# A Mamba block and a two-expert layer on one core: the octet jobs one slot later, ScalarE's and GpSimd's slots in another order

## The chip, the cores and the metric

One core of a Trainium2 chip runs the whole program. The metric is device time in microseconds (us) of one execution; less is better. TensorE (PE) multiplies into PSUM, VectorE (DVE) and ScalarE (ACT) read PSUM, GpSimd (POOL) works between SBUF tiles, and SyncE (SP) issues the DMAs.

## The reference, cut to what matters

```python
xBC, z, A_log = split(u_norm @ W_in.T)                # 16 sequences of 256 tokens, 4352 conv channels
xBC = silu(conv_b + sum(xBC[t-3+w] * conv_w[w] for w in range(4)))
x, B, C = split(xBC)                                  # 32 heads, state 64, head size 8
cs = cumsum(-softplus(A_log))                         # within chunks of 128 tokens
Y  = (C B^T * exp(segsum(A))) x                       # inside a chunk
   + C state * exp(cs)                                # from the chunk before
y  = (Y + D * x) * silu(z);  yn = y * rsqrt(mean(y*y) + eps) * rms_w
x1 = u + layernorm(yn @ W_out)
out = x1 + layernorm(expert_mlp(layernorm(x1)))       # two experts, chosen by token
```

## The kernel before

The 16 sequences are taken in 8 passes of two (512 tokens), and after them the expert layer runs over the same tokens. Each engine has its instructions written out by hand, in the order of 32 **slots** per pass; semaphores alone tie the engines together. Slot n belongs to one 128-row tile of the convolution channels (slots 0 and 1 to two). For its tile PE runs `project` (L913, six matmuls of 512 columns into one of two `p_proj` banks), ScalarE takes the newest of the four taps (`newest_tap`, L1208, with the bias), and VectorE adds the other three (`taps`, L1619). `project` of a tile waits until VectorE has done the last tap of the tile two before, so the three engines run in a ring.

Other work is hung into the slots:

- **Heads.** Head g of the pass is mixed by VectorE in slot g + 11 (`LAG`; L1625). Before that GpSimd subtracts the cumulative sums (L1386) and masks the result (L1390), ScalarE takes the exponential (`decays`, L1244), and PE computes the scores of two heads (L990). Every four slots PE multiplies four mixed heads by x (`mix_quad`, L1006); that frees their `decay` buffers, for which GpSimd's subtractions wait. `LEAD` and `decays_of` say how many slots ahead a head's exponential runs: part of them at a slot's start (`last_heads`), part behind the tap (`early_heads`).
- **Octets.** Eight slots make eight B and C tiles. In slots 1 and 2 of the next eight ScalarE runs their silu (L1217, 128x1024). Then `octet_of` counts octet steps from `NEXT` = 10: steps 0 and 1 transpose B (`BT`, L1027), step 2 forms the chunk's states (`ST`, L1043), step 3 transposes them (`SX`, L1052), step 4 multiplies them by C (`YO`, L1064). One slot after each, `take_octet` copies the result out: ScalarE `b_tok` and `st_x` (L1247), VectorE `states` (L1607) and `y_off` (L1634), and GpSimd adds `y_off` (`add_off`, L1440). Steps of the fourth octet fall into slots 2 to 6 of the next pass (names with "-").
- **Once a pass.** ScalarE's softplus in slot 3 (L1236, L1239), VectorE's `softplus_sum`, PE's cumulative sums in slots 4 and 5 (`CST` L954, `CSK`), the silu of x and of z (L1222, L1230), the squares of the gated y in slot 16 (L1301), `take_off` (L1272) in slots 12 and 24. GpSimd normalizes the block's output in slots 23 to 26 (`pow_of` L1402, `norm_out` L1446, `add_residual` L1407) and the next pass's input in slots 27 to 29 (`norm_apply` L1455), whose transposes PE runs in slot 31.

All short results on PE go through three banks `p_t` in the order of `JOBS`: a job waits until the third job before it has been taken.

The order inside a slot of ScalarE and GpSimd is the order of these lines:

```python
for head in last_heads(n, i) + (early_heads(n, i) if n % QH == 0 else []):   # ScalarE, L1306
    decays(*head)
if n == 3:
    softplus(i)
take_octet(n, i)
```

Of the kernel before, what the change touches and what calls it, by code (L numbers as in the profile page):

```python
# [12 lines left out]
P = 128  # L13
# [40 lines left out]
def slot_jobs(n, first):  # L54
    jobs = ["XH0+", "XH1+"] if n == SLOTS - 1 else [f"ZA{c}" for c in za_blocks(n)]
    q, v, tag = octet_of(n)
    if not (tag and first):
        if v in (0, 1):
            jobs.append(f"BT{q}{v}{tag}")
        if v in (2, 3):  # L60
            jobs.append(f"{'ST' if v == 2 else 'SX'}{q}{tag}")
    if n == NEXT:
        jobs.append("XD")
    if n in X_TOKENS:
        jobs.append(f"XT{X_TOKENS.index(n)}")
# [12 lines left out]

NEXT = LAG - 1
X_TOKENS = (14, 30)  # L80
OUT_JOBS = {15: "YT0-", 17: "OP0-", 18: "YT1-", 20: "OP1-"}
JOBS = {first: sum((slot_jobs(n, first) for n in range(SLOTS)), []) for first in (True, False)}
# [492 lines left out]
def mamba_block(nc, w_hi, w_lo, u_in, xh_hi, xh_lo, w_up, w_down, u, w_tiles, w_za, z_bias, conv_w, conv_b, d_skip, rms_w, w_out, mats, pick, marks, cs_dram, x1_dram, b_up, b_down, w_gate, out):  # L575


    with ExitStack() as ctx:
# [170 lines left out]

        def exp_heads(n, i):  # L750

            return exp_heads(0, i + 1) if n == SLOTS else last_heads(n, i) + early_heads(n, i)

        def quad_at(n, i):

# [153 lines left out]
        def _(pe):  # L909
# [179 lines left out]
            def heads_and_octets(n, i):  # L1089

                now = heads_at(n, i)
                if now and now[0] < PAIRS and now[1] % 2 == 0:
                    scores(*now)
                if i < PAIRS:
                    for c in za_blocks(n)[1:]:
                        project_za(i, c)
                ii, q, v, tag = octet(n, i)
                if v in (0, 1):
                    b_transposes(ii, q, v, i, tag)
                if v == 2:  # L1100
                    chunk_states(ii, q, i, tag)
                if v == 3:
                    state_transposes(ii, q, i, tag)
                if n == NEXT and i < PAIRS:
                    early_transposes(i)
                if n in X_TOKENS:
                    x_transposes(i, X_TOKENS.index(n))
                if v == 4:
                    y_from_state(ii, q, i, tag)
# [77 lines left out]
        def _(act):  # L1187
# [99 lines left out]

            def take_octet(n, i):

                ii, q, v, tag = octet(n - 1, i)  # L1290
                if v in (0, 1):
                    copy_out(b_tok[:, v], take(f"BT{q}{v}{tag}", i)[:])
                if v == 2:
                    copy_out(st_x[:], take(f"ST{q}{tag}", i)[:, 0:2 * P])

            def squares(i):
                wait_taken(act, "YH1-", i + 1)
# [5 lines left out]
            def one_pass(i):  # L1303
                first = i == 0
                for n in range(SLOTS):
                    for head in last_heads(n, i) + (early_heads(n, i) if n % QH == 0 else []):  # L1306
                        decays(*head)
                    if n == 3:
                        softplus(i)
                    take_octet(n, i)  # L1310
                    if n == NEXT + 1:
                        take_early_x(i)
                    if n - 1 in X_TOKENS:
                        take_x(i, X_TOKENS.index(n - 1))
                    if n == 6:
                        take_cs_beyond(i)
                    if n in (12, 24):
                        take_off(i, n // HALF)
                    if n < XT:
                        newest_tap(i, 2 * n)  # L1320
                    newest_tap(i, seq(n), n)
                    for head in early_heads(n, i) if n % QH else []:
                        decays(*head)
                    if n % QT in (1, 2):
                        q, h = (n // QT - 1) % QUADS, n % QT - 1
                        if n > QT or not first:
                            silu_pairs(i if n > QT else i - 1, q, h)
                        if n == QT + 1:
                            silu_x(i)
                        if n == 2 * QT + 2:  # L1330
                            silu_z(i)
# [36 lines left out]
        def _(pool):  # L1368
# [3 lines left out]
            pool.memset(x_dec[:], 0.0).then_inc(s_init, 1)  # L1372
            pool.wait_ge(s_init, 4)

            def decay_exponents(i, g):
# [8 lines left out]
                v = decay[:, g % NL].rearrange("p (c l) -> p c l", c=NBC)  # L1384
                row = cs_rows[:, (i * PIECES + g // 2) % RING, g % 2].rearrange("p (c l) -> p c l", c=NBC)
                pool.tensor_tensor(v, row, cs_tok[:, i % 2, :, g].unsqueeze(2).broadcast_to([P, NBC, P]),  # L1386
                                   ALU.subtract).then_inc(s_sub, 1)
                pool.wait_ge(s_sub, i * SLOTS + g + 1)
                pool.sem_inc(s_held, 1)
                pool.affine_select(out=v, in_=v, compare_op=ALU.is_ge, fill=-1e30, base=0,  # L1390
                                   pattern=[[0, NBC], [1, P]], channel_multiplier=-1).then_inc(s_mask, 1)

            def exponents_at(n, i):

                now = [head for head in exp_heads(n, i) if head[1] % QH == 0]
                soon = [head for head in exp_heads(n + 1, i) if head[1] % QH]
                for head in now + soon:
                    decay_exponents(*head)

            def pow_of(out, src, done, ready, value, i):  # L1400
                pool.wait_ge(ready, value)
# [27 lines left out]

            def add_off(n, i):  # L1430

                ii, q, v, tag = octet(n - 1, i)
                if v == 4:
                    wait_taken(pool, f"YO{q}{tag}", i)
# [23 lines left out]
            def one_pass(i):  # L1458
                first = i == 0
                for n in range(SLOTS):  # L1460
                    exponents_at(n, i)
                    if n == NEXT + 1:
                        x_decayed(i)
                    if n in (12, 13):
                        x_skipped(i, n - 12)
                    add_off(n, i)
                    if not first:
                        if n == 23:
                            pow_of(rstd2[:], ve2[:], s_ln2pow, s_ln2, i * 9, i)
                        if n in (24, 25):  # L1470
                            norm_out(i - 1, n - 24)
                        if n == 26:
                            add_residual(i - 1)
                    if n == 27:
# [20 lines left out]
        def _(dve):  # L1495
# [207 lines left out]
            def one_pass(i):  # L1703
                first = i == 0
                for n in range(SLOTS):
# [7 lines left out]
                    if n < XT:  # L1713
# [2 lines left out]
                        taps(i, m - 1, 2)  # L1716
                        taps(i, m - 1, 1)
                    taps(i, m - 1, 0)
                    if n == SLOTS - 1:
                        take_norm(i)  # L1720
                    taps(i, m, 2)
                    if n and now:
                        mix(*now)
                    taps(i, m, 1)
                    if n == 3:
                        softplus_sum(i)
                    if n == 12 and not first:
                        take_y_half(i - 1, 1, i)
                    if n == 28:
# [115 lines left out]
```

## Time and profile before

| what | value |
|---|---|
| median of 3 runs (lowest to highest) | 1263.66 us (1261.48 to 1264.63) |
| the profiled execution: its own time | 1262.04 us |
| its span in the trace | 1260.2 us |
| the 8 passes | to some 1000 us |
| the expert layer | from some 1030 us to the end |

The profiled execution spent 1.8 us outside its span. A pass is read from one first tap of ScalarE's (`xT`) to the next. In a timeline the square bracket is the idle time of that engine just ahead of the instruction, and the operation that ended it.

### The profile page before, as it was taken

What the parts mean: (1) busy time and instruction counts of PE and PEld (TensorE: products, weight loads), DVE (VectorE), ACT (ScalarE), POOL (GpSimd) and SP (SyncE); (2) the same over time, 40 slices, a digit from 0 to 9 for tenths busy, and PEclk for the clock granted to TensorE, in tenths of its full rate; (3) what the DMA queues carried; (4) which work ended last, traced back from release to release, by engine and by line L of the source; (5) the groups of instructions that cost most, each with busy time, mean ns of one, the idle gap of its engine ahead of it and who ended that gap; (6) DMA issues with size and microseconds to landing.
All of it is one profiled execution on the core that took longest, in us unless ns stands there. A gap on an engine that the chain in (4) does not pass through costs nothing.

```text
span 1260.2 us, 24759 instructions
## 1 busy us (share of the span) xinstructions
PE 1071.9 (85%) x9264; PEld 841.8 (67%) x9264; DVE 1020.0 (81%) x1889; ACT 784.0 (62%) x1166; POOL 743.0 (59%) x800
## 2 busy tenths in 40 slices
PE   3798889888888888888888888888888789999996
PEld 3566666666666666666666666666666568899995
DVE  7888889888988898789878988889888754776564
ACT  3576676666666666667667666666676662554452
POOL 1167446754685559455936593659365826667765
PEclk9899999999999999899999999999999888999998
DMA  5222123222321332123212221223222431113111
GB/s 206 78 85 68 68 87 109 68 68 95 117 68 54 104 108 80 55 95 102 85 51 96 100 84 62 101 85 104 72 86 70 137 91 35 50 51 89 62 35 50
DMA packets 53415, 104.29 MB, mean 83 GB/s; under 512 B 4656, under 2 KB 35760, under 8 KB 52784
## 3 DMA queue, kind: packets, MB, share of 16 engines
q1 hardware_dynamic: 53296, 102.71, 24.4%
q8 instruction: 74, 1.21, 0.4%
q14 instruction: 45, 0.37, 0.1%
HBM read 93.78 MB, written 8.91 MB: 81 GB/s over the span
## 4 chain that ended last, share of the span: by engine, by line
PE 29%; ACT 23%; POOL 20%; DVE 14%; issue 10%; DMA 2%; POOLq 0%; SPq 0%; ACTq 0%; DVEq 0%
PE p_proj L913 7%; POOL decay L1386 7%; ACT bc L1217 6%; PE p_proj L269 6%; DVE bc L1619 6%; ACT bc L1208 5%; POOL decay L1390 4%; PE p_g L269 3%; POOL u_norm L1446 3%; PE p_g L990 3%; ACT L1217 2%; ACT L1244 2%; PE p_t L269 2%; POOL u_norm L1455 2%; ACT b_tok L1247 2%
## 5 line engine op out<-in xcount | busy, mean ns | idle before, releaser
L1619 DVE SCALAR_TENSOR_TENSOR bc<-p_proj,cw,bc 128x510 f32<-128x510 f32 (+2 forms) x768 | 561.0, 740 | 120.4 <-ACT bc L1208 113.8
L1386 POOL TENSOR_TENSOR decay<-cs_rows,cs_tok 128x512 f32<-128x512 f32 x256 | 269.7, 1054 | 208.8 <-PE p_y L1006 165.0
L1208 ACT ACTIVATE bc<-p_proj,cb,cw 128x512 f32<-128x512 f32 x256 | 197.5, 771 | 157.9 <-PE p_proj L913 157.9
L913 PE MATMUL p_proj<-xh_hi,w_hi 128*128 128x512 f32 x544 | 244.0, 449 | 59.2 <-DVE bc L1619 42.5
L1244 ACT ACTIVATE decay<-decay 128x512 f32<-128x512 f32 x256 | 158.8, 627 | 146.5 <-POOL decay L1390 144.9
L913 PE MATMUL p_proj<-xh_hi,w_lo 128*128 128x512 f32 x544 | 217.6, 400 | 0.0
L913 PE MATMUL p_proj<-xh_lo,w_hi 128*128 128x512 f32 x544 | 217.4, 400 | 0.0
L1390 POOL TENSOR_SCALAR_AFFINE_SELECT decay<-decay 128x512 f32<-128x512 f32 x256 | 164.5, 642 | 59.6 <-POOL decay L1386 59.6
L1625 DVE TENSOR_TENSOR decay<-p_g,decay 128x512 f32<-128x512 f32 x256 | 174.2, 681 | 12.9 <-PE p_g L990 12.8
L913 PEld LDWEIGHTS p_proj<-xh_hi,w_hi 128*128 128x128 f32 x544 | 103.7, 191 | 121.0 <-DVE bc L1619 69.7
L990 PEld LDWEIGHTS p_g<-bc 64*128 64x128 f32 x2048 | 128.4, 191 | 79.1 <-issue 78.8
L990 PE MATMUL p_g<-bc 64*128 64x128 f32 x2048 | 152.0, 288 | 32.7 <-DVE decay L1625 32.4
L1217 ACT ACTIVATE bc<-bc 128x1024 f32<-128x1024 f32 x128 | 127.9, 1049 | 0.4
L913 PEld LDWEIGHTS p_proj<-xh_hi,w_lo 128*128 128x128 f32 x544 | 104.3, 192 | 24.9
L913 PEld LDWEIGHTS p_proj<-xh_lo,w_hi 128*128 128x128 f32 x544 | 104.7, 193 | 12.4
L1440 POOL TENSOR_TENSOR xd<-xd,y_off 128x256 f32<-128x256 f32 x32 | 23.5, 734 | 94.4 <-DVE y_off L1634 94.4
L477 DVE TENSOR_TENSOR w_lo<-xT,w_hi 128x512 fp32r<-128x512 f32 x64 | 48.8, 762 | 34.0 <-ACT w_hi L363 33.8
L1006 PE MATMUL p_y<-decay,x_pad 128*32 128x128 f32 x2048 | 69.4, 276 | 0.0
L1027 PE MATMUL p_t<-mats_sb,bc 128*128 128x128 f32 x256 | 43.3, 294 | 23.7 <-ACT bc L1217 23.7
L358 ACT ACTIVATE xT<-p_proj,bu 128x512 f32<-128x512 f32 x64 | 44.1, 688 | 31.0 <-PE p_proj L269 28.4
L1006 PEld LDWEIGHTS p_y<-decay,x_pad 128*32 128x32 f32 x2048 | 52.2, 110 | 10.0 <-issue 6.7
L1027 PEld LDWEIGHTS p_t<-mats_sb,bc 128*128 128x128 f32 x256 | 28.4, 146 | 40.6 <-issue 21.2
(168 smaller groups left out, 2042.1 us busy)
## 6 DMA issues: line engine op xcount, KB each, us to landing
cs_rows<-sums SPq DMA_DIRECT2D x128, 512.0 KB, 3.7
bc<-w_tiles SPq DMA_DIRECT2D x4, 1088.0 KB, 8.5
x_in<-u SPq DMA_DIRECT2D x8, 512.0 KB, 5.2
z_raw<-u SPq DMA_DIRECT2D x8, 512.0 KB, 4.0
x_dram<-u_norm SPq DMA_DIRECT2D x8, 512.0 KB, 3.3
x_in<-x_dram SPq DMA_DIRECT2D x8, 512.0 KB, 4.3
bc<-x_dram SPq DMA_DIRECT2D x8, 512.0 KB, 4.9
out<-bc SPq DMA_DIRECT2D x7, 512.0 KB, 3.2
```

The lines of the kernel that those rows point to most:

```text
L269: r = nc.tensor.matmul(out_, x, y, start=(first and m == 0), stop=(last and m == 2))
L913: r = nc.tensor.matmul(out, x, y, start=(k == 0 and m == 0), stop=(last and m == 2))
L990: r = nc.tensor.matmul(p_g[e][:, c * P:(c + 1) * P], bc[rows, tb, c * P:(c + 1) * P], bc[rows, tb + 1, c * P:(c + 1) * P], start=True, sto ...
L1006: r = nc.tensor.matmul(p_y[32 * k:32 * (k + 1), c * P:(c + 1) * P], x_pad[:, at:at + 32], decay[:, (QUAD * t + k) % NL, c * P:(c + 1) * P] ...
L1027: r = nc.tensor.transpose(t[:, (2 * j + b) * P:(2 * j + b + 1) * P], bc[:, tb, 2 * b * P:(2 * b + 1) * P], ident)
L1208: nc.scalar.activation(dst, p_proj[m % 2][:], ACT.Identity, bias=cb[:, m:m + 1], scale=cw[:, m, TAPS - 1:TAPS]).then_inc(s_tap3, 1)
L1217: nc.scalar.activation(v, v, ACT.Silu).then_inc(s_silu, 1)
L1244: nc.scalar.activation(decay[:, g % NL], decay[:, g % NL], ACT.Exp).then_inc(s_exp, 1)
L1386: pool.tensor_tensor(v, row, cs_tok[:, i % 2, :, g].unsqueeze(2).broadcast_to([P, NBC, P]), ALU.subtract).then_inc(s_sub, 1)
L1390: pool.affine_select(out=v, in_=v, compare_op=ALU.is_ge, fill=-1e30, base=0, pattern=[[0, NBC], [1, P]], channel_multiplier=-1).then_inc(s ...
L1619: nc.vector.scalar_tensor_tensor(out=d3[:, :, shift:], in0=src[:, :, :SEQ - shift], scalar=cw[:, m, w:w + 1], in1=d3[:, :, shift:], op0=AL ...
L1625: nc.vector.tensor_tensor(decay[:, g % NL], p_g[g % 2][:], decay[:, g % NL], ALU.mult).then_inc(s_m, 1)
```

## The change

`NEXT` becomes 11, so every octet step and its taking stand one slot later on all engines; the transposes of x stay in slot 10 under a name of their own, `XD_SLOT`. ScalarE's `newest_tap` comes first in slots 3, 11, 19 and 27, ahead of copies and softplus; in slots 0, 8, 16 and 24 the early exponential goes behind the tap; the silu of x goes ahead of the pairs', that of z into slot 19, the second `take_off` into slot 25. GpSimd subtracts for all heads of a slot before it masks any, takes most heads one slot sooner, and its `norm_out` and `add_residual` stand one slot sooner, `norm_out` ahead of `add_off`. `softplus_sum` moves to slot 4.

```diff
-    if n == NEXT:
+    if n == XD_SLOT:
         jobs.append("XD")
...
-NEXT = LAG - 1
+NEXT = LAG
+XD_SLOT = LAG - 1
...
-            return exp_heads(0, i + 1) if n == SLOTS else last_heads(n, i) + early_heads(n, i)
+            return exp_heads(n - SLOTS, i + 1) if n >= SLOTS else last_heads(n, i) + early_heads(n, i)
...
+        def octet_behind(n, i):
+
+            body = i if n else i - 1
+            ii, q, v, tag = octet(n - 1 if n else SLOTS - 1, body) if body >= 0 else (None,) * 4
+            return body, ii, q, v, tag
...
             def one_pass(i):
                 first = i == 0
                 for n in range(SLOTS):
-                    for head in last_heads(n, i) + (early_heads(n, i) if n % QH == 0 else []):
+                    for head in last_heads(n, i):
                         decays(*head)
-                    if n == 3:
-                        softplus(i)
+                    tap_first = n % QT == 3
+                    if tap_first:
+                        newest_tap(i, seq(n), n)
+                    if n == 2 * QT + 3:
+                        silu_z(i)
                     take_octet(n, i)
...
+                    if n == 3:
+                        softplus(i)
...
-                    if n in (12, 24):
+                    if n in (12, 25):
                         take_off(i, n // HALF)
...
-                    newest_tap(i, seq(n), n)
-                    for head in early_heads(n, i) if n % QH else []:
+                    if not tap_first:
+                        newest_tap(i, seq(n), n)
+                    for head in early_heads(n, i):
                         decays(*head)
+                    if n == QT + 1:
+                        silu_x(i)
...
                 now = [head for head in exp_heads(n, i) if head[1] % QH == 0]
-                soon = [head for head in exp_heads(n + 1, i) if head[1] % QH]
+                soon = [head for head in exp_heads(n + 1, i) if head[1] % QH == 1]
+                soon += [head for head in exp_heads(n + 2, i) if head[1] % QH > 1]
                 for head in now + soon:
-                    decay_exponents(*head)
+                    exponent(*head)
+                for head in now + soon:
+                    causal(*head)
...
-                    add_off(n, i)
                     if not first:
                         if n == 23:
                             pow_of(rstd2[:], ve2[:], s_ln2pow, s_ln2, i * 9, i)
-                        if n in (24, 25):
-                            norm_out(i - 1, n - 24)
-                        if n == 26:
+                        if n in (23, 24):
+                            norm_out(i - 1, n - 23)
+                        if n == 25:
                             add_residual(i - 1)
+                    add_off(n, i)
...
+                    if n == 4:
+                        softplus_sum(i)
...
-                    if n == 3:
-                        softplus_sum(i)
```

ScalarE from the second silu pair of slot 2 to the tap of slot 4, before (L1208 is the tap, L1247 `b_tok` a copy of a `BT`, L1236 and L1239 softplus, L1244 the exponential):

```order
L1217 ACTIVATE bc<-bc 128x1024 x2
L1236 ACT_TABLE_LOAD
L1236 ACTIVATE a_abs<-a_abs 128x128
L1239 ACT_TABLE_LOAD
L1239 ACTIVATE a_abs<-a_abs 128x128
L1247 ACTIVATE b_tok<-p_t 128x512
L1208 ACTIVATE bc<-p_proj,cb,cw 128x512
L1244 ACT_TABLE_LOAD
L1244 ACTIVATE decay<-decay 128x512
L1247 ACTIVATE b_tok<-p_t 128x512
L1208 ACTIVATE bc<-p_proj,cb,cw 128x512
```

and in the changed program, whose lines stand 7 lower on this engine (L1215 the tap, L1254 a copy, L1243 and L1246 softplus, L1251 the exponential, the last row the tap of slot 4):

```order
L1224 ACTIVATE bc<-bc 128x1024 x2
L1215 ACTIVATE bc<-p_proj,cb,cw 128x512
L1243 ACT_TABLE_LOAD
L1243 ACTIVATE a_abs<-a_abs 128x128
L1246 ACT_TABLE_LOAD
L1246 ACTIVATE a_abs<-a_abs 128x128
L1251 ACT_TABLE_LOAD
L1251 ACTIVATE decay<-decay 128x512
L1254 ACTIVATE b_tok<-p_t 128x512
L1215 ACTIVATE bc<-p_proj,cb,cw 128x512
```

The tap of slot 3 moved ahead of softplus, and one copy instead of two stands between softplus and the tap of slot 4. The table loads are as many as before.

GpSimd in slots 23 to 26, before (L1440 `add_off`, L1402 the power -1/2, L1386 and L1390 a head's subtraction and mask, L1446 `norm_out`, L1407 `add_residual`):

```order
L1440 TENSOR_TENSOR xd<-xd,y_off 128x2x128
L1402 TENSOR_TENSOR rstd<-ve,mhalf 128x4
L1386 TENSOR_TENSOR decay<-cs_rows,cs_tok 128x512
L1390 AFFINE_SELECT decay<-decay 128x512
L1386 TENSOR_TENSOR decay<-cs_rows,cs_tok 128x512
L1390 AFFINE_SELECT decay<-decay 128x512
L1446 TENSOR_SCALAR u_norm<-u_norm,mv,rstd 128x256 x4
L1407 TENSOR_TENSOR u_norm<-u_norm,z_raw 128x1024
```

and now (L1458, L1420, L1399, L1405, L1464, L1425 are the same operations):

```order
L1420 TENSOR_TENSOR rstd<-ve,mhalf 128x4
L1464 TENSOR_SCALAR u_norm<-u_norm,mv,rstd 128x256 x2
L1399 TENSOR_TENSOR decay<-cs_rows,cs_tok 128x512 x2
L1405 AFFINE_SELECT decay<-decay 128x512 x2
L1464 TENSOR_SCALAR u_norm<-u_norm,mv,rstd 128x256 x2
L1458 TENSOR_TENSOR xd<-xd,y_off 128x2x128
L1425 TENSOR_TENSOR u_norm<-u_norm,z_raw 128x1024
```

The first half of `norm_out` moved ahead of the subtractions of heads 16 and 17, the two subtractions now stand ahead of both masks, and `add_off` moved behind the second half.

TensorE from the `YO` of the first octet in slot 14 to the quad of slot 16, before (L913 `project` of slot 15, L990 scores, L1075 transposes of the gated y, L1006 the quad):

```order
L1064 MATMUL p_t<-bc,states 64x128 x8
L913 MATMUL p_proj<-xh_hi,w_hi 128x512
L913 MATMUL p_proj<-xh_lo,w_hi 128x512
L913 MATMUL p_proj<-xh_hi,w_lo 128x512
L913 MATMUL p_proj<-xh_hi,w_hi 128x512
L913 MATMUL p_proj<-xh_lo,w_hi 128x512
L913 MATMUL p_proj<-xh_hi,w_lo 128x512
L990 MATMUL p_g<-bc 128x128 x8
L1075 MATMUL p_t<-mats_sb,y_sum 128x128 x4
L1006 MATMUL p_y<-decay,x_pad 32x128 x16
```

and now, from the last matmul of slot 15's `project` (L1071 `YO`, L1082, L1013):

```order
L920 MATMUL p_proj<-xh_hi,w_lo 128x512
L997 MATMUL p_g<-bc 128x128 x8
L1071 MATMUL p_t<-bc,states 64x128 x8
L1082 MATMUL p_t<-mats_sb,y_sum 128x128 x4
L1013 MATMUL p_y<-decay,x_pad 32x128 x16
```

`YO`, which stood ahead of slot 15's `project`, now stands behind its scores and ahead of the quad. The same holds for slots 7, 23 and 31.

## Rows read from the trace of the kernel before

**Rows 1.** The page, part 1: busy us (share of the span) and instructions.

```profile
PE 1071.9 (85%) x9264; PEld 841.8 (67%) x9264; DVE 1020.0 (81%) x1889; ACT 784.0 (62%) x1166; POOL 743.0 (59%) x800
```

**Rows 2.** Stretches of one pass each: us, busy by engine, granted clock, DMA.

```profile
136.49:260.78 124.29, 107.31 (x983) 80.82 (x982) 107.71 (x192) 83.05 (x124) 74.74 (x86) 0.97 0.25 84
383.40:505.90 122.50, 104.66 (x983) 78.85 (x982) 107.32 (x191) 82.92 (x125) 74.74 (x86) 1.00 0.26 85
505.90:631.04 125.14, 107.47 (x983) 80.63 (x983) 107.38 (x191) 83.03 (x124) 74.77 (x86) 0.97 0.25 84
631.04:755.60 124.56, 106.59 (x985) 80.15 (x985) 107.77 (x191) 82.93 (x125) 74.78 (x86) 0.99 0.24 84
```

**Rows 3.** Timeline of VectorE, pass from 383.40: start, length, operation, idle before.

```profile
384.17 2.31 DVE L1619 SCALAR_TENSOR_TENSOR xT<-p_proj,cw,xT 128x510 f32<-128x510 f32 x3 [0.54 <-ACT xT L1208]
...
402.36 0.75 DVE L1619 SCALAR_TENSOR_TENSOR bc<-p_proj,cw,bc 128x510 f32<-128x510 f32 x1 [3.50 <-ACT bc L1208]
...
412.38 0.75 DVE L1619 SCALAR_TENSOR_TENSOR bc<-p_proj,cw,bc 128x510 f32<-128x510 f32 x1 [0.36 <-ACT bc L1208]
...
419.67 0.75 DVE L1619 SCALAR_TENSOR_TENSOR bc<-p_proj,cw,bc 128x510 f32<-128x510 f32 x1 [1.10 <-ACT bc L1208]
...
426.48 0.75 DVE L1619 SCALAR_TENSOR_TENSOR bc<-p_proj,cw,bc 128x510 f32<-128x510 f32 x1 [1.34 <-ACT bc L1208]
...
448.17 0.75 DVE L1619 SCALAR_TENSOR_TENSOR bc<-p_proj,cw,bc 128x510 f32<-128x510 f32 x1 [1.09 <-ACT bc L1208]
...
466.04 0.75 DVE L1619 SCALAR_TENSOR_TENSOR bc<-p_proj,cw,bc 128x510 f32<-128x510 f32 x1 [0.65 <-ACT bc L1208]
...
478.09 0.75 DVE L1619 SCALAR_TENSOR_TENSOR bc<-p_proj,cw,bc 128x510 f32<-128x510 f32 x1 [1.68 <-ACT bc L1208]
```

**Rows 4.** Timeline of ScalarE, slots 3 and 4 of that pass.

```profile
397.95 1.28 ACT L1236 ACT_TABLE_LOAD   x1
...
401.08 0.58 ACT L1247 ACTIVATE b_tok<-p_t 128x512 f32<-128x512 f32 x1
401.56 0.77 ACT L1208 ACTIVATE bc<-p_proj,cb,cw 128x512 f32<-128x512 f32 x1
402.34 1.28 ACT L1244 ACT_TABLE_LOAD   x1
403.64 0.63 ACT L1244 ACTIVATE decay<-decay 128x512 f32<-128x512 f32 x1
...
404.65 0.77 ACT L1208 ACTIVATE bc<-p_proj,cb,cw 128x512 f32<-128x512 f32 x1
```

**Rows 5.** Timeline of TensorE, slots 4, 6 and 25 of that pass.

```profile
404.90 0.64 PE L1043 MATMUL p_t<-b_tok,x_dec 128*32 128x128 f32 x16 [2.98 <-ACT b_tok L1247]
...
411.40 1.09 PE L1064 MATMUL p_t<-bc,states 128*64 128x128 f32 x16
...
479.58 1.16 PE L990 MATMUL p_g<-bc 64*128 64x128 f32 x16 [1.48 <-DVE decay L1625]
```

**Rows 6.** Stretches around slots 3 to 5, of two passes.

```profile
402.80:409.30 6.50, 4.40 (x50) 3.58 (x50) 6.07 (x11) 4.63 (x8) 4.72 (x6) 1.00 0.03 8
525.30:531.80 6.50, 4.40 (x28) 3.51 (x29) 5.74 (x10) 3.51 (x6) 4.72 (x6) 0.59 0.02 5
```

**Rows 7.** Timeline of GpSimd, slots 23 to 29 of the pass from 383.40.

```profile
472.80 0.73 POOL L1440 TENSOR_TENSOR xd<-xd,y_off 128x256 f32<-128x256 f32 x1 [5.52 <-DVE y_off L1634]
473.48 1.04 POOL L1402 TENSOR_TENSOR rstd<-ve,mhalf 128x4 f32<-128x4 f32 x1
474.50 1.05 POOL L1386 TENSOR_TENSOR decay<-cs_rows,cs_tok 128x512 f32<-128x512 f32 x1
...
478.29 4.84 POOL L1446 TENSOR_SCALAR u_norm<-u_norm,mv,rstd 128x256 f32<-128x256 f32 x4
...
494.68 2.42 POOL L1455 TENSOR_SCALAR u_norm<-x_in,mv,rstd 128x256 f32<-128x256 f32 x2
```

**Rows 8.** Timeline of ScalarE, slot 25 of that pass.

```profile
478.87 0.76 ACT L1208 ACTIVATE bc<-p_proj,cb,cw 128x512 f32<-128x512 f32 x1
```

More of the change, by code:

```diff
@@ L1103, in heads_and_octets @@
                     state_transposes(ii, q, i, tag)
-                if n == NEXT and i < PAIRS:
+                if n == XD_SLOT and i < PAIRS:
                     early_transposes(i)
@@ L1288, in take_octet @@
             def take_octet(n, i):
-                ii, q, v, tag = octet(n - 1, i)
+                body, ii, q, v, tag = octet_behind(n, i)
                 if v in (0, 1):
-                    copy_out(b_tok[:, v], take(f"BT{q}{v}{tag}", i)[:])
+                    copy_out(b_tok[:, v], take(f"BT{q}{v}{tag}", body)[:])
                 if v == 2:
-                    copy_out(st_x[:], take(f"ST{q}{tag}", i)[:, 0:2 * P])
+                    copy_out(st_x[:], take(f"ST{q}{tag}", body)[:, 0:2 * P])
             def squares(i):
@@ L1305, in one_pass @@
                 for n in range(SLOTS):
-                    for head in last_heads(n, i) + (early_heads(n, i) if n % QH == 0 else []):
+                    for head in last_heads(n, i):
                         decays(*head)
-                    if n == 3:
-                        softplus(i)
+                    tap_first = n % QT == 3
[3 more added lines that the diff above has]
+                        silu_z(i)
                     take_octet(n, i)
-                    if n == NEXT + 1:
+                    if n == XD_SLOT + 1:
                         take_early_x(i)
@@ L1327, in one_pass @@
                             silu_pairs(i if n > QT else i - 1, q, h)
[L1328 to L1331, printed above, removed]
                     if not first and n == 2 * QT:
@@ L1373, in _, with decay_view, exponent @@
             pool.wait_ge(s_init, 4)
-            def decay_exponents(i, g):
+            def decay_view(g):
+                return decay[:, g % NL].rearrange("p (c l) -> p c l", c=NBC)
+            def exponent(i, g):
                 if g % 2 == 0:
@@ L1383, in decay_exponents, with causal @@
                     pool.wait_ge(s_y, i * NQUAD + g // QUAD - 1)
-                v = decay[:, g % NL].rearrange("p (c l) -> p c l", c=NBC)
                 row = cs_rows[:, (i * PIECES + g // 2) % RING, g % 2].rearrange("p (c l) -> p c l", c=NBC)
-                pool.tensor_tensor(v, row, cs_tok[:, i % 2, :, g].unsqueeze(2).broadcast_to([P, NBC, P]),
+                pool.tensor_tensor(decay_view(g), row, cs_tok[:, i % 2, :, g].unsqueeze(2).broadcast_to([P, NBC, P]),
                                    ALU.subtract).then_inc(s_sub, 1)
+            def causal(i, g):
                 pool.wait_ge(s_sub, i * SLOTS + g + 1)
                 pool.sem_inc(s_held, 1)
-                pool.affine_select(out=v, in_=v, compare_op=ALU.is_ge, fill=-1e30, base=0,
+                pool.affine_select(out=decay_view(g), in_=decay_view(g), compare_op=ALU.is_ge, fill=-1e30, base=0,
                                    pattern=[[0, NBC], [1, P]], channel_multiplier=-1).then_inc(s_mask, 1)
@@ L1430, in add_off @@
             def add_off(n, i):
-                ii, q, v, tag = octet(n - 1, i)
+                body, ii, q, v, tag = octet_behind(n, i)
                 if v == 4:
-                    wait_taken(pool, f"YO{q}{tag}", i)
+                    wait_taken(pool, f"YO{q}{tag}", body)
                     if q % 2 == 0:
@@ L1461, in one_pass @@
                     exponents_at(n, i)
-                    if n == NEXT + 1:
+                    if n == XD_SLOT + 1:
                         x_decayed(i)
@@ L1677, in take_octet @@
             def take_octet(n, i):
-                ii, q, v, tag = octet(n - 1, i)
+                body, ii, q, v, tag = octet_behind(n, i)
                 if v == 3:
-                    take_states(ii, q, i, tag)
+                    take_states(ii, q, body, tag)
                 if v == 4:
-                    take_y_off(ii, q, i, tag)
+                    take_y_off(ii, q, body, tag)
             def takes(n, i):
```

## The prediction

> **What bounds the kernel now.** I read the page's engine shares first, then stretches of one pass, then VectorE's timeline, then ScalarE's, TensorE's and GpSimd's at the places where VectorE stands still. No engine is full: TensorE is busy for 85% of the span, VectorE for 81%, ScalarE for 62%, GpSimd for 59% [rows 1]. Inside a pass VectorE comes nearest: 107.32 us of 122.50 [rows 2]. TensorE's share there is no larger, and its busy time is of pipelined matmuls. So a pass is what VectorE has to do and some 15 us in which it stands, and I count the change by those gaps. Nearly every gap ends with ScalarE's tap [rows 3]: 3.50 us in slot 3, 0.36 in slot 6, 1.10 in slot 8, 1.34 in slot 10, 1.09 in slot 16, 0.65 in slot 21, 1.68 in slot 24, 0.54 at the pass's start. GpSimd waits long, but for buffers, and is mostly ahead.
>
> The passes are not equal: 122.50 us at a granted clock of 1.00, but 124.29, 125.14 and 124.56 at 0.97 to 0.99 [rows 2]. The difference lies behind slot 3: TensorE stood for 2.98 us there [rows 5], and in one pass the stretch behind it ran at a granted clock of 1.00, in another at 0.59, so mostly at the lower level [rows 6].
>
> **The change, part by part.** "Ahead" is by how much VectorE reaches the first of its three taps of a slot earlier than before, in a pass at full clock.
>
> *Slots 2 to 8.* ScalarE works here without a gap [rows 4]. From 397.95 to 401.08 it runs softplus (3.13 us), then a copy (0.48), the tap of slot 3 (0.78), a table load and the exponential of head 26, a second copy, and the tap of slot 4 at 404.65. Now the tap of slot 3 starts at 397.95, 3.6 us sooner, and the gap of 3.50 goes. But what follows is the same work less one copy: 397.95 + 0.79 + 3.13 + 0.1 (the load now follows softplus) + 1.30 + 0.53 + 0.48 = 404.3. The tap of slot 4 gains only 0.35 us. VectorE, done with slot 3 by 401, waits for it there: the long gap moves one slot on. What does gain is TensorE. It no longer waits 2.98 us for the copy ahead of `ST` [rows 5]; the cumulative sums start behind `softplus_sum` at about 402.4, and `project` of slot 5 three us earlier. The later gaps of 0.36 and 1.10 us, the latter also because the tap of slot 8 no longer waits for an exponential, mostly close: by slot 8 VectorE is bound by its own work from 405.1 on. Ahead: 0.35 + 0.36 + 1.10, and 0.2 of small gaps, less 0.3 for new ones, 1.7 us.
>
> *Slots 9 to 12.* The quad of slot 8 comes 0.6 sooner. Subtracting twice before masking delays the first exponential by about 0.8 and brings the second 0.2 sooner, and it is the second that stands ahead of slot 9's tap; that is one us sooner. The four pair silus, the table load and the silu of x fill ScalarE as before, so the gap of 1.34 in slot 10 grows to some 2.3. Slot 11's tap stands ahead of its copies, slot 12's behind one copy less. Ahead at slot 12: 1.7 - 0.25 = 1.45 us.
>
> *Slots 13 to 22.* Moved `states` and `y_off` cost VectorE what they did. `YO` (1.09 us [rows 5]) now stands on TensorE between the scores and the quad of slot 16, so the quad, and with it the subtraction of head 8, comes 0.5 later, net of an earlier `project`. The tap of slot 16 is freed of the exponential; its gap of 1.09 falls to 0.4. But the exponential and the squares then stand ahead of slot 17's tap, which comes 0.6 later. The copy of `BT` leaves the way of slot 19's tap, and `ST` that of slot 21's `project`: its 0.65 goes. Together 0, bounds -1.0 (the 0.6 is kept, and more) and +1.7 (both gaps close).
>
> *Slots 23 to 30.* The tap of slot 24 stood behind an exponential and `take_off`; freed of them, it gains up to 1.68 less what `YO` adds ahead of the quad, 1.0. Against that GpSimd now runs the power at 473.48 [rows 7], or 1.3 sooner without `add_off`, and then half of `norm_out`, 4.84 / 2 = 2.42 us, ahead of heads 16 and 17. The second mask comes about 0.7 later than before, and `take_off` (0.3) stands behind it, so slot 25's tap, at 478.87 before [rows 8], is one us late, and the silus behind it pass that on to slot 26. By slot 28, where ScalarE had slack, it is made good. Together 0, bounds +1.7 and -1.7 (the half of `norm_out` less `add_off`'s 0.7, never recovered).
>
> *Slot 31 and 0.* The first tap no longer stands behind head 24's exponential: its 0.54 us goes. GpSimd's input norm, whose second half ended at 497.1 [rows 7], ends 2.1 us later, as one more head stands before it; by the rows its transposes can then still start within 0.4 us of before. +0.5, bounds -2 and +0.54.
>
> So 1.45 + 0 + 0 + 0.5 = 1.95 us in each of seven passes, 13.7; the first pass, which has no older octet, and the drain behind the last one at nothing, bounds 2 us either way. To this the clock: 1.8 + 2.6 + 2.1 = 6.5 us over 122.50 in three passes [rows 2], which go if TensorE's idle of 2.98 us goes; by the sum its longest is then about 1.5, an idle that a pass at a granted clock of 1.00 has too, 1.48 before slot 25's scores [rows 5]. Sum 20.2 us off 1262.04, the profiled execution's own time (1.8 us outside its span): 1241.8. The median of the runs is 1.6 above that execution, so **1243.4 us**.
>
> [...]
>
> **Rivals.**
>
> *The stall is paid out in full.* If the tap of slot 4 is not tied to the copies and loads as I think, slots 3 to 8 give 3.5 + 0.36 + 1.10 instead of 1.7: 4.5 us or more in each of eight passes, 1262 - 36 = 1226, median 1228. For it: the tap itself moves by 3.6 us. Against: ScalarE has no gap in slots 3 and 4 [rows 4].
>
> *The clock still falls.* VectorE's gap now lies in slot 4, and TensorE may stand as long a little later. Then only 13.7 are gained: 1250.
>
> *The waits only move.* What I call made good in slots 17 and 25 (0.6 + 1.05 per pass) is not, and the clock falls as before: 7 x (1.95 - 1.65) = 2, so 1262.
>
> *Slower: GpSimd sets the pass's end.* From `norm_out` to the input norm GpSimd has no gap: before from 472.80 to past the pass's end [rows 7]. If the chain to the input norm's second half comes not 2.1 but 5 us later (the power waits for VectorE's statistics, head 20 for its quad in slot 28, the norm for the store), slot 31's transposes, `project` of slot 0 and all behind come 3 us late in each pass. It decides from 2.5 us past before: then the loss eats the 1.95. At 5 us it is 7 x (3 - 1.95) = 7.4 more than before, without the clock's gain: 1271. Against: GpSimd stands for 5.52 us ahead of slot 23 [rows 7], from which it can start sooner.
>
> **How the numbers follow.** My forecast has a chance of 0.52, the stall in full 0.14, the clock 0.12, moved waits 0.10, GpSimd 0.12. The predicted time is the forecast's, 1243. Its own bounds (per pass 0.3 to 3.8, the clock 0 to 6.5) give about 1228 to 1262; the range is 1227 to 1262, which leaves out the slower rival and the ends. A measurement of this kernel tells some 0.3%, 3.8 us, from no change, so faster is below 1259.9 and slower above 1267.5. Faster: 0.50 + 0.14 + 0.12 = 0.76; the same: 0.13, the moved waits and a rest of the forecast; slower: 0.11.
>
> **What would show it.** Right: passes of about 120.5 us and all alike; the 3.50 gap of VectorE replaced by one of 2 to 3 us a slot later; no TensorE idle of 2.98 ahead of `ST`, and a granted clock of 1.00 behind slot 3; the tap of slot 24 ahead of its exponential, that of slot 25 one us after it was due; the first tap of a pass with no gap. Wrong: a gap in slot 31 or 0 that ends with the input norm; passes still of two lengths; a tap of slot 4 that comes three us sooner.

## The result, and the profile after

The change made the kernel slower: 1277.89 us (median of 4, 1275.02 to 1280.01) against 1264.14 us of the kernel before beside it, a ratio of 1.0109 with a 95% interval of 1.0081 to 1.0136. The forecast was 1243. The profiled execution took 1277.51 us, its span is 1275.6.

The page, part 1 (busy us, share of the span, instructions), and then stretches of one pass each, in the columns of [rows 2]:

```profile
PE 1074.6 (84%) x9264; PEld 850.7 (67%) x9264; DVE 1024.4 (80%) x1889; ACT 784.6 (62%) x1166; POOL 735.2 (58%) x800
```

```profile
264.96:391.37 126.41, 107.11 (x985) 81.17 (x984) 107.83 (x190) 83.06 (x124) 73.78 (x86) 0.97 0.26 83
391.37:517.14 125.77, 106.44 (x984) 80.74 (x983) 107.75 (x190) 83.06 (x124) 74.36 (x86) 0.98 0.27 84
517.14:643.22 126.08, 106.94 (x984) 81.44 (x984) 107.92 (x190) 83.06 (x123) 73.67 (x86) 0.97 0.24 83
```

The work is the same; the passes are alike now, as forecast, but at 126 us and not at 120.5. From the first pass's start to the eighth's the changed kernel loses 16.9 us (872.26 against 855.38), behind that it gains 1.9. VectorE's timeline of the pass from 391.37, which answers to [rows 3], says where (the last row is the next pass's first):

```profile
392.18 2.31 DVE L1637 SCALAR_TENSOR_TENSOR xT<-p_proj,cw,xT 128x510 f32<-128x510 f32 x3 [1.95 <-ACT xT L1215]
...
412.97 0.75 DVE L1637 SCALAR_TENSOR_TENSOR bc<-p_proj,cw,bc 128x510 f32<-128x510 f32 x1 [2.39 <-ACT bc L1215]
...
492.35 0.75 DVE L1637 SCALAR_TENSOR_TENSOR bc<-p_proj,cw,bc 128x510 f32<-128x510 f32 x1 [1.20 <-ACT bc L1215]
499.68 0.75 DVE L1637 SCALAR_TENSOR_TENSOR bc<-p_proj,cw,bc 128x510 f32<-128x510 f32 x1 [1.85 <-ACT bc L1215]
...
511.09 0.69 DVE L1578 TENSOR_TENSOR xh_lo<-p_t,xh_hi 128x512 fp32r<-128x512 f32 x1
...
514.39 0.68 DVE L1643 TENSOR_TENSOR decay<-p_g,decay 128x512 f32<-128x512 f32 x1
514.98 0.41 DVE L1652 TENSOR_TENSOR y_off<-p_t,e_off 128x256 f32<-128x256 f32 x1
517.95 2.31 DVE L1637 SCALAR_TENSOR_TENSOR xT<-p_proj,cw,xT 128x510 f32<-128x510 f32 x3 [2.55 <-ACT xT L1215]
```

The 3.50 us of slot 3 are gone and 2.39 stand in slot 4. Slot 26 has a new gap of 1.20, slot 28 one of 1.85 where it had 0.99, and the largest new ones are the 1.95 to 2.55 us ahead of each pass's first taps from the second pass on, where there were at most 0.9. TensorE at that place:

```profile
507.64 0.60 PE L932 MATMUL p_t<-mats_sb,u_norm 128*128 128x128 f32 x4
508.42 0.66 PE L932 MATMUL p_t<-mats_sb,u_norm 128*128 128x128 f32 x4 [0.18 <-DVE states L1625]
509.00 1.16 PE L997 MATMUL p_g<-bc 64*128 64x128 f32 x16
510.10 1.09 PE L1071 MATMUL p_t<-bc,states 128*64 128x128 f32 x16
511.12 1.08 PE L1013 MATMUL p_y<-decay,x_pad 128*32 128x128 f32 x32
512.13 0.50 PE L920 MATMUL p_proj<-xh_hi,w_hi 128*128 128x512 f32 x1
...
512.70 0.40 PE L920 MATMUL p_proj<-xh_hi,w_lo 128*128 128x512 f32 x1
515.45 0.71 PE L920 MATMUL p_proj<-xh_hi,w_hi 128*128 128x512 f32 x1 [2.36 <-DVE y_off L1652]
```

`project` of slot 0 stops between its first three matmuls and its last three, for 2.36 us, until VectorE has taken `y_off`. The same idle of 2.35 to 2.37 us, with the same releaser, stands at all seven pass boundaries. The matmuls don't read `y_off`: their operand `xh_lo` was ready at 511.78. They wait for a number. A take is the read of a TensorE result out of its bank; each take of VectorE's adds one to a counter. `project` asks, for half k of the input, that this counter has reached a value:

```python
pe.wait_ge(s_tdone["dve"], taken_before("dve", i) + k + 1 - KT)   # KT = 2 halves
```

`taken_before` counts all of VectorE's takes up to the pass's end. Before the change the last two were the two halves of the input, so the second-last sufficed for half 0 and the last for half 1. With the octets one slot later the third octet's `YO` falls into slot 31, behind the input's transposes, and its take into slot 0 of the next pass, behind two mixes and three taps (511.70 to 514.98). It is now the last of the count, so half 1 waits for it (and half 0 for both halves of the input).

Three stretches, around slots 3 to 5 as in [rows 6], behind an idle of 1.87 us ahead of slot 27's `project` (its rows stand below), and at the next pass's start:

```profile
409.67:416.17 6.50, 5.02 (x53) 3.62 (x51) 3.90 (x7) 5.43 (x9) 5.51 (x7) 1.00 0.01 3
490.00:498.00 8.00, 6.69 (x62) 5.05 (x63) 6.52 (x10) 7.28 (x9) 7.07 (x7) 0.79 0.61 193
517.14:521.14 4.00, 4.00 (x20) 3.64 (x20) 2.33 (x4) 1.68 (x3) 2.47 (x4) 0.77 0.49 162
```

```profile
491.21 0.49 PE L920 MATMUL p_proj<-xh_hi,w_hi 128*128 128x512 f32 x1 [1.87 <-DVE bc L1637]
...
493.85 1.74 PE L997 MATMUL p_g<-bc 64*128 64x128 f32 x16
```

Behind slot 3 the granted clock is 1.00 in every pass. It falls in slot 27 instead (scores of 1.74 us, 1.16 at the upper level), and, behind the false wait, at the start of four of the seven passes (0.73 to 0.77 over 4 us; 1.00 in the other three).

### The profile page after: what moved, and what is told of

Same layout as the page of the kernel before. It is cut to its first block, busy times and chain, and to the rows that moved or that the text cites. A ratio compares the mean times of both kernels' runs of the same rounds, so it can differ in the third digit from the quotient of the medians.

```text
span 1275.6 us, 24759 instructions
## 1 busy us (share of the span) xinstructions
PE 1074.6 (84%) x9264; PEld 850.7 (67%) x9264; DVE 1024.4 (80%) x1889; ACT 784.6 (62%) x1166; POOL 735.2 (58%) x800
## 4 chain that ended last, share of the span: by engine, by line
PE 37%; ACT 21%; DVE 20%; issue 13%; POOL 7%; DMA 1%; POOLq 0%; ACTq 0%; SPq 0%; DVEq 0%
PE p_proj L920 10%; DVE bc L1637 8%; ACT bc L1215 7%; PE p_proj L270 6%; PE p_g L997 6%; ACT bc L1224 5%; DVE decay L1643 4%; PE p_y L1013 3%; PE p_g L270 3%; PE p_t L270 2%; ACT L1224 2%; POOL decay L1399 2%; ACT decay L1251 2%; PE p_t L920 2%; PE p_t L1034 1%
## 5 line engine op out<-in xcount | busy, mean ns | idle before, releaser
L1399 POOL TENSOR_TENSOR decay<-cs_rows,cs_tok 128x512 f32<-128x512 f32 x256 | 268.3, 1058 | 336.8 <-PE p_y L1013 292.5
L1215 ACT ACTIVATE bc<-p_proj,cb,cw 128x512 f32<-128x512 f32 x256 | 197.7, 772 | 232.9 <-PE p_proj L920 231.3
L920 PE MATMUL p_proj<-xh_hi,w_hi 128*128 128x512 f32 x544 | 243.7, 448 | 102.6 <-DVE bc L1637 73.8
L920 PE MATMUL p_proj<-xh_lo,w_hi 128*128 128x512 f32 x544 | 218.3, 401 | 0.0
L997 PEld LDWEIGHTS p_g<-bc 64*128 64x128 f32 x2048 | 134.1, 197 | 102.3 <-issue 70.1
L997 PE MATMUL p_g<-bc 64*128 64x128 f32 x2048 | 156.5, 294 | 52.9 <-DVE decay L1643 52.7
L1405 POOL TENSOR_SCALAR_AFFINE_SELECT decay<-decay 128x512 f32<-128x512 f32 x256 | 159.6, 635 | 30.8 <-POOL decay L1399 30.8
L1251 ACT ACTIVATE decay<-decay 128x512 f32<-128x512 f32 x256 | 155.7, 624 | 23.7 <-POOL decay L1405 23.1
L1013 PE MATMUL p_y<-decay,x_pad 128*32 128x128 f32 x2048 | 71.2, 281 | 0.0
L1013 PEld LDWEIGHTS p_y<-decay,x_pad 128*32 128x32 f32 x2048 | 53.4, 112 | 11.8 <-issue 9.3
L270 PE MATMUL p_proj<-xh_hi,w_hi 128*128 128x512 f32 x128 | 53.8, 421 | 1.2 <-ACT xT L359 1.2
L1420 POOL TENSOR_TENSOR rstd<-ve,mhalf 128x4 f32<-128x4 f32 x17 | 17.6, 1035 | 61.8 <-DVE ve L1693 58.4
L270 PE MATMUL p_proj<-xh_lo,w_hi 128*128 128x512 f32 x128 | 50.9, 397 | 0.0
```

The costliest lines, as they stand in the source:

```text
L270: r = nc.tensor.matmul(out_, x, y, start=(first and m == 0), stop=(last and m == 2))
L920: r = nc.tensor.matmul(out, x, y, start=(k == 0 and m == 0), stop=(last and m == 2))
L997: r = nc.tensor.matmul(p_g[e][:, c * P:(c + 1) * P], bc[rows, tb, c * P:(c + 1) * P], bc[rows, tb + 1, c * P:(c + 1) * P], start=True, sto ...
L1013: r = nc.tensor.matmul(p_y[32 * k:32 * (k + 1), c * P:(c + 1) * P], x_pad[:, at:at + 32], decay[:, (QUAD * t + k) % NL, c * P:(c + 1) * P] ...
L1215: nc.scalar.activation(dst, p_proj[m % 2][:], ACT.Identity, bias=cb[:, m:m + 1], scale=cw[:, m, TAPS - 1:TAPS]).then_inc(s_tap3, 1)
L1251: nc.scalar.activation(decay[:, g % NL], decay[:, g % NL], ACT.Exp).then_inc(s_exp, 1)
```

## The experiments

Two theories: the count costs the pass's start (some 2.4 us in seven passes), and the half of `norm_out` ahead of heads 16 and 17 costs slots 25 to 28. The rivals were that GpSimd's late input norm or `YO`'s own 1.09 us set the pass's end.

| kernel | median us | ratio to before, 95% interval |
|---|---|---|
| exact wait | 1254.83 | 0.9936 [0.9922, 0.9950] |
| output norm put back | 1269.67 | 1.0051 [1.0038, 1.0065] |
| both | 1254.82 | 0.9936 [0.9924, 0.9949] |
| octets alone | 1282.91 | 1.0159 [1.0139, 1.0180] |
| octets alone, exact wait | 1264.16 | 1.0002 [0.9990, 1.0014] |
| ScalarE's order alone | 1283.05 | 1.0148 [1.0133, 1.0163] |
| GpSimd's order alone | 1304.72 | 1.0320 [1.0301, 1.0338] |
| both, and input norm in one piece | 1240.71 | 0.9816 [0.9800, 0.9832] |
| exact wait, GpSimd as before | 1254.66 | 0.9921 [0.9904, 0.9939] |
| exact wait, input norm in one piece | 1252.97 | 0.9907 [0.9890, 0.9924] |
| fastest, softplus first again | 1253.99 | 0.9916 [0.9898, 0.9933] |
| exact wait, GpSimd as before, input norm in one piece | 1276.28 | 1.0087 [1.0066, 1.0108] |

**Exact wait.** In the changed kernel:

```diff
-                        pe.wait_ge(s_tdone["dve"], taken_before("dve", i) + k + 1 - KT)
+                        pe.wait_ge(s_tdone["dve"], taken_before("dve", i) + k + 1 - KT - (1 if i else 0))
```

> The changed kernel; only the wait ahead of each half of the pass's first project counts one take of VectorE less in passes 1 to 7, so that it asks for the two halves of the normalized input and no longer for the third octet's y_off. Theory (false wait): TensorE's idle of 2.36 us in the middle of that project, which ended with y_off in all seven passes, is the loss; it goes, VectorE's gap ahead of the first taps falls from 1.95 to 2.55 us to under 0.4, passes are some 2.4 us shorter, and the time is 1277.9 - 7 x 2.4 = 1261, between 1256 and 1264. Rival (GpSimd's input norm, which ends 2.26 us later, or YO's 1.09 us ahead of the quad of slot 0, sets the pass's end): the gap stays over 1.2 us, and the time is over 1270.

1254.83, 23 us less than the change, 9 less than before and a little under the range expected. VectorE goes from `y_off` into the first taps with no gap:

```profile
504.39 0.41 DVE L1652 TENSOR_TENSOR y_off<-p_t,e_off 128x256 f32<-128x256 f32 x1
504.72 2.30 DVE L1637 SCALAR_TENSOR_TENSOR xT<-p_proj,cw,xT 128x510 f32<-128x510 f32 x3
```

Neither the input norm nor `YO` set the pass's end. The seven gaps of the changed kernel sum to 15.7 us. ScalarE shows more of the loss, in its last tap of a pass and the first of the next, before the change, with it, and with the exact wait:

```profile
500.04 0.77 ACT L1208 ACTIVATE bc<-p_proj,cb,cw 128x512 f32<-128x512 f32 x1
505.89 0.76 ACT L1208 ACTIVATE xT<-p_proj,cb,cw 128x512 f32<-128x512 f32 x1
```

```profile
507.92 0.78 ACT L1215 ACTIVATE bc<-p_proj,cb,cw 128x512 f32<-128x512 f32 x1 [1.16 <-PE p_proj L920]
517.14 0.78 ACT L1215 ACTIVATE xT<-p_proj,cb,cw 128x512 f32<-128x512 f32 x1 [7.27 <-PE p_proj L920]
```

```profile
497.32 0.78 ACT L1215 ACTIVATE bc<-p_proj,cb,cw 128x512 f32<-128x512 f32 x1 [1.14 <-PE p_proj L920]
503.31 0.78 ACT L1215 ACTIVATE xT<-p_proj,cb,cw 128x512 f32<-128x512 f32 x1 [4.02 <-PE p_proj L920]
```

At the seven boundaries this takes 8.61 to 9.22 us with the change and 5.97 to 6.00 with the exact wait, 20.5 us less in all. The clock at the passes' starts is 1.00 in all seven.

**Output norm put back**, in the changed kernel, and then **both edits**:

```diff
+                    add_off(n, i)
                     if not first:
...
-                        if n in (23, 24):
-                            norm_out(i - 1, n - 23)
-                        if n == 25:
+                        if n in (24, 25):
+                            norm_out(i - 1, n - 24)
+                        if n == 26:
                             add_residual(i - 1)
-                    add_off(n, i)
```

> The changed kernel; only GpSimd's norm_out, add_residual and add_off stand as before the change (add_off first, norm_out in slots 24 and 25, add_residual in 26). Theory (two losses): half of norm_out ahead of heads 16 and 17 delays slot 25's tap, TensorE then idles 1.87 us ahead of slot 27's project and its clock falls to 0.55 to 0.63 in a stretch of 4 us of every pass; with the norm back the tap of slot 25 gains some 1.5 us, the clock stays at 1.00 there, passes are 2 us shorter, and the time is 1277.9 - 14 = 1264, between 1260 and 1269; the gap at the pass's start, which y_off sets, stays. Rival (nothing lies on those slots, as the false wait takes up what they give): 1276 to 1280, the gap at the pass's start longer by what slots 25 to 28 gain.

> Both edits, the exact wait and GpSimd's norm as before the change. Theory (the two losses add): 1277.9 - 17 - 14 = 1247, between 1240 and 1254. Rival (with the false wait gone the input norm on GpSimd is next and takes the gain): within 4 us of the exact wait alone.

Alone it gives 8 us, less than expected: slot 25's tap comes 0.9 us sooner and slot 28's 1.5, the clock stays at 1.00 there, and the gap of 1.95 at the pass's start stays. With the exact wait it gives nothing more, as the rival had it. By slot 31 ScalarE's tap is then 1.6 us ahead of the kernel before, and the pass's end takes it back. GpSimd, TensorE and VectorE there (pass from 384.47):

```profile
495.80 2.06 POOL L1399 TENSOR_TENSOR decay<-cs_rows,cs_tok 128x512 f32<-128x512 f32 x2
497.81 1.23 POOL L1405 TENSOR_SCALAR_AFFINE_SELECT decay<-decay 128x512 f32<-128x512 f32 x2
499.02 2.43 POOL L1473 TENSOR_SCALAR u_norm<-x_in,mv,rstd 128x256 f32<-128x256 f32 x2
```

```profile
501.51 1.09 PE L932 MATMUL p_t<-mats_sb,u_norm 128*128 128x128 f32 x8 [2.10 <-POOL u_norm L1473]
```

```profile
502.27 0.69 DVE L1576 CAST xh_hi<-p_t 128x512 fp32r<-128x512 f32 x1 [1.54 <-PE p_t L932]
```

Two heads stand between the halves of the input norm, the transposes wait 2.10 us for the second half and VectorE 1.54 for them.

**Both, and the input norm in one piece**, ahead of those two heads:

```diff
-                    if n in (28, 29):
-                        norm_apply(i + 1, i, (0, 1) if n == 28 else (2, 3))
+                    if n == 28:
+                        norm_apply(i + 1, i, range(NBC))
```

> The changed kernel with the exact wait and norm_out as before the change, and both halves of the input norm in slot 28, ahead of the two heads that stood between them (3.3 us of GpSimd). Theory (there the transposes of the next input wait 2.10 us for the input norm's second half and VectorE 1.54 us for them, which is what ate the gain of slots 25 to 31): the wait goes, passes are 1.4 us shorter, 1254.8 - 7 x 1.5 = 1244, between 1240 and 1250. Rival (the store of the output, for which the input norm waits, or the two later heads take its place): over 1251.

1240.71, 1.8% below the kernel before and the fastest of all. The passes:

```profile
377.08:498.41 121.33, 104.23 (x985) 79.32 (x984) 107.88 (x191) 83.18 (x123) 73.75 (x86) 1.00 0.26 86
498.41:619.40 120.99, 104.20 (x985) 79.38 (x984) 107.87 (x191) 83.17 (x124) 73.74 (x86) 1.00 0.26 87
```

The transposes no longer wait for the norm, and the clock is 1.00 in both; in the first of these passes TensorE's longest idle is 1.56 us.

**One piece with `norm_out` left where the change has it:**

> The changed kernel with the exact wait and both halves of the input norm in slot 28, norm_out left where the change puts it (half of it ahead of heads 16 and 17). Theory (in this order the transposes of the next input wait for no norm, so nothing is gained at the pass's end, and slots 25 to 28 keep TensorE's idle of 1.87 us and the lower clock behind it): 1254, between 1250 and 1258. Rival (it is the input norm alone that counts): under 1246.

1252.97: the input norm was not what held that order; slots 25 to 28 were. The two losses on GpSimd hide each other, and each edit is worth little without the other.

**The change's parts, each alone on the kernel before.** The octets are the lines of `NEXT`, `XD_SLOT`, `octet_behind` and `take_off`; ScalarE's part includes `softplus_sum`.

> The kernel before with the octets one slot later and nothing else of the change (take_off in slot 25, the transposes of x stay). Theory: the false wait comes with this part alone, TensorE idles some 2.4 us in the middle of the first project of a pass, which ends with y_off, and the time is that of the kernel before + 7 x 2.0 = 1278, between 1270 and 1284. Rival (the wait comes from GpSimd's or ScalarE's new order): no idle of over 1 us there, and within 5 us of the kernel before.

> The kernel before with the octets one slot later (as in the octets alone) and the exact wait of the pass's first project. Theory: the false wait is 1.95 us of VectorE's gap in seven passes, the rest of the octets' loss (slot 31's tap 3.4 us late) is real, so 1282.9 - 7 x 1.95 = 1269, between 1265 and 1273. Rival (the false wait is all that the octets cost): 1264, within 4 us of the kernel before.

With its own line numbers the octets alone show the same 2.36 us:

```profile
519.36 0.50 PE L920 MATMUL p_proj<-xh_hi,w_hi 128*128 128x512 f32 x1 [2.36 <-DVE y_off L1641]
```

and with the exact wait the kernel is as fast as before, so the rival of the second text holds: all 19 us that the later octets cost come with the count, more than its gaps alone.

> The kernel before with ScalarE's new order alone (tap first in slots 3, 11, 19, 27, softplus behind the copies and softplus_sum in slot 4, early exponential behind the tap, the silu of x behind slot 9's tap, that of z in slot 19); octets and GpSimd as before. Theory (ScalarE's order is what gains, 3 us by slot 8 in the changed kernel against the octets alone): TensorE's 2.98 us of idle ahead of ST goes, the clock does not fall behind slot 3, and the time is 1264 - 6 - 8 x 1 = 1250, between 1243 and 1257. Rival (the copies need the octets' extra slot): within 4 us of the kernel before, with an idle of TensorE of over 2 us in slots 3 to 5.

> The kernel before with GpSimd's new order alone (both subtractions ahead of the masks, heads sooner, norm_out in slots 23 and 24 ahead of add_off); octets and ScalarE as before. Theory (half of norm_out ahead of heads 16 and 17 costs slot 25's tap 0.7 us and, through TensorE's idle, the clock): slower by 1 us a pass or so, 1272, between 1266 and 1278. Rival (an earlier output norm only gives slack): within 4 us of the kernel before.

Both expectations missed. ScalarE's order alone is 19 us slower. Without the octets' extra slot, slot 3's copies still stand ahead of `ST` (2.98 us of idle as before), and the silu of x (1.06 us), now ahead of the pairs', and slot 9's tap, 2.8 us later than before, delay the pairs' transposes in slot 10 (an idle of 2.74 us, where there were 0.81):

```profile
411.88 1.08 PE L1043 MATMUL p_t<-b_tok,x_dec 128*32 128x128 f32 x16 [2.98 <-ACT b_tok L1247]
434.48 0.63 PE L1027 MATMUL p_t<-mats_sb,bc 128*128 128x128 f32 x4 [2.74 <-ACT bc L1217]
```

These are readings of the trace; no run takes them apart.

GpSimd's order alone is 41 us slower. Half of `norm_out` again stands ahead of heads 16 and 17, and on ScalarE the tap of slot 24 still stands behind head 16's exponential, so it waits for the mask, and VectorE for it:

```profile
494.11 0.63 ACT L1244 ACTIVATE decay<-decay 128x512 f32<-128x512 f32 x1 [6.31 <-POOL decay L1394]
...
494.95 0.76 ACT L1208 ACTIVATE bc<-p_proj,cb,cw 128x512 f32<-128x512 f32 x1
```

```profile
495.74 0.75 DVE L1626 SCALAR_TENSOR_TENSOR bc<-p_proj,cw,bc 128x510 f32<-128x510 f32 x1 [4.70 <-ACT bc L1208]
```

**GpSimd wholly as before the change**, with the exact wait (octets and ScalarE new); and the same with the input norm in one piece:

> The changed kernel with the exact wait and with GpSimd's whole order as before the change (each head subtracted and masked by itself, heads one slot later, norm_out in slots 24 and 25, add_off first). Theory (octets and ScalarE's order carry the gain; only one head, not two, then stands between the halves of the input norm): the input norm's second half ends some 1.9 us sooner than with the norm alone put back, and the time is 1254.8 - 7 x 1.2 = 1246, between 1240 and 1252. Rival (ScalarE's taps now stand behind masks that come later, as in ScalarE's order alone, which was 19 us slower than before): over 1258.

> The changed kernel with the exact wait, GpSimd's whole order as before the change, but both halves of the input norm in slot 28. Theory (subtracting for all heads of a slot ahead of the masks, and a slot sooner, brings nothing of its own): within 4 us of 1240.7. Rival (ScalarE's order needs the earlier heads): over 1250.

The first met neither text. In the pass from 382.87 an exponential ahead of slot 9's tap waits for its mask, and the tap comes 1.15 us later than in the kernel with both edits. Behind an idle of 1.94 us TensorE's next scores then run at the lower level (2.08 us, 1.16 at the upper one):

```profile
420.19 0.63 ACT L1251 ACTIVATE decay<-decay 128x512 f32<-128x512 f32 x1 [1.06 <-POOL decay L1405]
```

```profile
427.94 2.08 PE L997 MATMUL p_g<-bc 64*128 64x128 f32 x16 [1.94 <-DVE decay L1641]
```

So slot 12's tap comes at 51.04 us of the pass, against 48.38, and the pass's end gives most of it back. In the second the theory fell. One piece of 4.84 us ahead of heads that come just in time leaves ScalarE's copies behind their exponentials, and TensorE waits for one:

```profile
504.45 0.66 PE L1059 MATMUL p_t<-mats_sb,st_x 128*128 128x128 f32 x2 [2.92 <-ACT st_x L1254]
```

So GpSimd's new order of the heads (subtractions first, most heads a slot sooner) is worth some 35 us to the fastest kernel (1276.28 against 1240.71).

**Softplus ahead of slot 3's copy and tap again**, in the fastest kernel:

```diff
+                    if n == 3:
+                        softplus(i)
-                    tap_first = n % QT == 3
+                    tap_first = n % QT == 3 and n > 3
```

and `softplus_sum` in slot 3, and no softplus behind the copies.

> The fastest so far (exact wait, norm_out as before, input norm in one piece) with softplus ahead of slot 3's copy and tap again and softplus_sum in slot 3: that part of the change undone. Theory (the stall of slot 3 moves to slot 4 only in part, and TensorE's idle of 2 to 3 us in slots 3 to 5 costs the clock in some passes): 8 x 0.7 + 6 = 12 us slower, 1252, between 1246 and 1258. Rival (the waits only move): within 3 us of 1240.7.

1253.99, as the theory had it: TensorE idles 2.39 us ahead of the cumulative sums, and the passes are 122 and 123.4 us in turn. In the 6.5 us behind slot 3 the granted clock is 1.00 in the shorter ones and 0.74 to 0.79 in the longer.

```profile
402.18 1.03 PE L961 MATMUL p_t<-mats_sb,sp 128*32 128x128 f32 x8 [2.39 <-DVE sp L1609]
```

## Why the prediction was wrong

*Slots 2 to 8: right in kind, too large.* The gap moved to slot 4, 2.39 us (2 to 3 forecast); the 2.98 ahead of `ST` went; VectorE's first tap of slot 8 starts 35.18 us into the pass (426.55 less 391.37) against 36.30 (419.67 less 383.37), 1.1 ahead and not 1.7. In the fastest kernel softplus behind slot 3's tap is worth 13 us.

*Slots 9 to 22.* Slot 10's gap is 1.78 (2.3 forecast), slot 21's is gone. By ScalarE's taps the lead is 0.9 us at slot 12 and 0.6 at slot 22, where 1.45 was kept. Slots 9 to 12 cost the 0.25 forecast; the rest of the miss is the smaller lead of slot 8, and 0.2 us in slots 13 to 22.

*Slots 23 to 30: failed in its last sentence.* GpSimd's rows answer to [rows 7]:

```profile
479.80 1.04 POOL L1420 TENSOR_TENSOR rstd<-ve,mhalf 128x4 f32<-128x4 f32 x1 [5.39 <-DVE ve L1693]
481.06 2.44 POOL L1464 TENSOR_SCALAR u_norm<-u_norm,mv,rstd 128x256 f32<-128x256 f32 x2 [0.22 <-POOL rstd L1420]
483.46 2.05 POOL L1399 TENSOR_TENSOR decay<-cs_rows,cs_tok 128x512 f32<-128x512 f32 x2
485.48 1.23 POOL L1405 TENSOR_SCALAR_AFFINE_SELECT decay<-decay 128x512 f32<-128x512 f32 x2
...
504.90 2.43 POOL L1473 TENSOR_SCALAR u_norm<-x_in,mv,rstd 128x256 f32<-128x256 f32 x2
```

VectorE's slot 24 is 1.25 us ahead, and slot 25's tap 0.7 late (one forecast), behind the two masks. But "by slot 28 it is made good" did not hold: TensorE idles 1.87 us ahead of slot 27, its clock falls, and slot 28's tap is 1.2 us later than before. The term's bound of 1.7 took that in; slot 31's slack took it back to 0.1 ahead.

*Slot 31 and 0: the step that failed.* The prediction gave it +0.5, bounds -2 and +0.54, and looked at the input norm alone; by the rows of ScalarE above it measured -2.8 to -3.4 at the boundaries. The norm's part nearly held: its second half ends 2.2 us later (2.1 forecast), and the transposes start 0.7 later (0.4 at most forecast). What it left out is who waits for the moved `y_off`: from ScalarE's last tap of a pass to the next pass's first there are 9.22 us, where there were 5.85. From 0.1 ahead that makes the pass 3.25 us longer than the one of 122.52. The prediction had put `YO` behind the scores in slot 31 and priced its 1.09 us on TensorE, but never asked whose count its take enters. The exact wait, one number on one line, gives 23 us.

*The bounds.* Added up, the four terms and their bounds reach from 3.25 us lost to 5.39 won per pass. The range took 0.3 to 3.8 and gives no reason. The mean loss of 2.4 us per pass (16.9 in seven) lies inside the terms' bounds.

*The clock.* Behind slot 3 it stayed at 1.00, as forecast. How much of the 6.5 us that gave, this kernel does not show, as the clock fell in slot 27 and at four starts instead: the mean of the profile is 0.97, no higher than before (0.98).

*The rivals.* The one with the right sign (GpSimd's input norm, 1271) had a chance of 0.12 and was near in size by another mechanism. Its own mechanism exists, but only where slots 25 to 28 run on time: in the two kernels with the output norm put back, where TensorE waits 2.1 us for the norm's second half.

## What to carry to other kernels

Where a wait counts events, each event that is moved across a boundary of the count changes what every waiter on it waits for. So of a moved step list the places where the semaphore it raises is compared, not only the readers of its result; a waiter named in the profile with an operand that it doesn't read is such a count. And a reordering over several engines can't be priced by parts: here each part alone cost 19 to 41 us, and two edits on GpSimd each gave under 4 us without the other and 14 together.

## What the runs showed of the hardware

An idle of 1.87 to 1.90 us on TensorE ahead of slot 27 was followed by a lower granted clock (0.55 to 0.63 in a stretch of 4 us) in all six full passes of the changed kernel, and in five of six with the exact wait. An idle of 2.36 us at a pass's end was followed by 1.00 at three of the seven starts and by 0.73 to 0.77 at the other four, and 2.98 by 1.00 in the pass of [rows 5]. So the length of one idle does not tell: the prediction's bar (an idle of 1.48 us is free, so 1.5 is) left open that 1.9 us might cost more often than 3. The Trainium skill, "TensorE: Matmul & The Clock Gate", section "HAM oscillation", tells of a kernel in which TensorE waits for a DMA ahead of each tile, longer than any of the idles named here, and starts every tile at the slow clock. Slot 27 shows the same fall behind 1.9 us (0.79 over 8 us).
